# ScalarE's order in the first stage: a slot's statistics parted in two, around the silu and the rows' copy

### What does this kernel compute?

```python
def _L0_xattn_ref(hidden_states, token_ids, Wg, Wu, Wd):
    expert_ids = jnp.minimum(jnp.clip(token_ids, 0, VOCAB - 1) // tokens_per_expert, E - 1)
    for e in range(E):                                    # E = 4, Wg = Wu = Wd = ctx
        g = jax.nn.silu(jnp.einsum('bsd,fd->bsf', hidden_states, Wg[e]))
        u = jnp.einsum('bsd,fd->bsf', hidden_states, Wu[e])
        y = jnp.einsum('bsf,df->bsd', g * u, Wd[e])
        out = jnp.where((expert_ids == e)[..., None], y, out)

x = x + jnp.tanh(g_xattn[0]) * _L0_xattn_ref(_layernorm(x), itok, ctx, ctx, ctx)
x = x + jnp.tanh(g_ffn[0]) * _L0_ffn_ref(_layernorm(x), w_gate, w_up, w_down)
...
```

### What was edited?

In ScalarE's loop the function `measure(j + 4)`, which stood at the end of an iteration, is cut into `middle(j + 4)` (the wait for the gather, and the mean) and `variance(j + 4)`. `middle` now follows `at(j)` at once, ahead of `silu(j + 1)` and `ht(j + 2)`; `variance` follows these two, ahead of `square` and `y(j)`. No instruction is added or dropped, and the other engines' programs stay as they are.

```diff
-                def measure(j):
+                def middle(j):
 
                     act.wait_ge(h_in[j % HR], 16 * (j // HR) + 16)
                     act.wait_ge(h_stats, j)
...
                     own.link(act.activation(centre_h[:, 0:1], both[:, 0:1], ACT.Copy, scale=D ** -0.5))
+
+                def variance(j):
+
+                    both = hmv[:, j % 4, :]
                     own.link(act.activation(unread_h, hin[:, j % HR, :], ACT.Square, scale=D ** -0.5, bias=centre_h[:, 0:1],
                                    accum_out=both[:, 1:2]))
                     act.activation(both[:, 1:2], both[:, 1:2], ACT.Copy, bias=EPS).then_inc(h_stats, 1)
...
                 for j in range(SLOTS):
                     at(j)
+                    if j + 4 < SLOTS:
+                        middle(j + 4)
                     if j + 1 < SLOTS:
                         silu(j + 1)
                     if j + 2 < SLOTS:
                         ht(j + 2)
+                    if j + 4 < SLOTS:
+                        variance(j + 4)
                     if j in TILED and tile_at(j) + 1 < NT:
                         square(tile_at(j) + 1)
                     y(j)
                     if j + 3 < SLOTS:
                         normal_h(j + 3)
-                    if j + 4 < SLOTS:
-                        measure(j + 4)
```

### Where does the old version spend its time?

One profiled execution on the slowest core, in us unless ns is written; L12 is line 12 of the kernel. 1 busy time (PEld: TensorE's weight loads), 2 busy tenths in 40 slices (PEclk: granted clock), 3 DMA queues, 4 the chain that ended last, 5 costly groups with the idle time before them and its releaser, 6 DMA issues.

```text
span 966.8 us, 15023 instructions
## 1 busy us (share of the span) xinstructions
PE 887.5 (92%) x4994; PEld 418.8 (43%) x5010; DVE 636.4 (66%) x1094; ACT 425.5 (44%) x1001; POOL 599.7 (62%) x520
## 2 busy tenths in 40 slices
PE   5998999959999989899999999988999999999981
PEld 4443444424443434444554455334544445454430
DVE  5886969578899887888888887971333334333322
ACT  5767777233555533766666654332211212121100
POOL 4687887448989897887777751124455455554450
PEclk9999999999999999999999999998999999999996
DMA  8499894483334234510004019978999999999978
GB/s 292 151 233 252 207 205 127 113 145 57 64 64 63 55 56 93 212 29 22 23 22 133 21 45 330 341 270 277 331 330 326 336 321 326 334 324 333 260 119 210
DMA packets 130858, 180.17 MB, mean 186 GB/s; under 512 B 75312, under 2 KB 75456, under 8 KB 130400
## 3 DMA queue, kind: packets, MB, share of 16 engines
q1 hardware_dynamic: 114112, 135.43, 46.4%
q0 software_dynamic: 16672, 43.79, 19.8%
HBM read 130.72 MB, written 35.48 MB: 172 GB/s over the span
## 4 chain that ended last, share of the span: by engine, by line
PE 48%; POOL 15%; issue 7%; DVE 6%; DMA 3%; ACT 1%; POOLq 0%; DVEq 0%; ACTq 0%
PE PS L1750 12%; PE PS L1768 8%; PE PS L1574 6%; PE PS L1545 6%; PE PS L1561 6%; POOL ARENA L775 4%; POOL ARENA L768 4%; PE PS L1718 3%; PE PS L386 2%; DMA SLAB<-odd_sum 2%; PE PS L1730 2%; DVE ARENA L1329 1%; PE PS L1508 1%; DVE ARENA L1328 1%; POOL ARENA L763 1%
## 5 line engine op out<-in xcount | busy, mean ns | idle before, releaser
L827 POOL TENSOR_TENSOR ARENA<-ARENA 128x512 f32<-128x512 f32 x128 | 130.4, 1041 | 41.4 <-DVE ARENA L1141 41.4
L1508 PE MATMUL PS<-SLAB,ARENA 128*128 128x512 bf16 x504 | 116.9, 386 | 11.5 <-DVE ARENA L1068 8.5
L1950 ACT ACTIVATE ARENA<-PS,ARENA 128x512 f32<-128x512 f32 x128 | 86.7, 685 | 38.1 <-DVE ARENA L1135 38.1
L1348 DVE TENSOR_TENSOR ARENA<-PS,ARENA 128x384 f32<-128x384 f32 x48 | 26.8, 558 | 104.2 <-ACT ARENA L2050 104.2
L2050 ACT ACTIVATE ARENA<-PS 128x192 f32<-128x192 f32 x48 | 15.9, 331 | 162.9 <-PE PS L1750 162.9
L1363 DVE TENSOR_SCALAR ARENA<-PS,ARENA 96x512 f32<-96x512 f32 x64 | 45.0, 742 | 63.2 <-PE PS L1768 52.8
L860 POOL DMA_INDIRECT ARENA<-rows,idx x64 | 59.7, 933 | 38.6 <-issue 16.8
L1508 PEld LDWEIGHTS PS<-SLAB,ARENA 128*128 128x128 bf16 x512 | 50.0, 99 | 75.7 <-issue 21.2
L1135 DVE TENSOR_REDUCE ARENA<-PS 128x2 f32<-128x1024 f32 x64 | 75.5, 1219 | 8.1 <-PE PS L1545 8.1
L867 POOL DMA_INDIRECT odd_sum<-ARENA,idx x32 | 45.6, 1425 | 56.3 <-DMA odd_sum<-ARENA,idx 55.4
L867 POOL DMA_INDIRECT out<-ARENA,idx x32 | 45.7, 1428 | 51.6 <-DMA out<-ARENA,idx 37.9
(11 more groups left out here) (282 smaller groups left out, 1740.2 us busy)
## 6 DMA issues: line engine op xcount, KB each, us to landing
SLAB<-in_L_ffn_w_gate SPq DMA_DIRECT2D x30, 384.0 KB, 13.1
SLAB<-in_L_ffn_w_up SPq DMA_DIRECT2D x30, 384.0 KB, 15.1
X<-in_L_ffn_w_down SPq DMA_DIRECT2D x14, 768.0 KB, 21.5
SLAB<-in_L_ffn_w_down SPq DMA_DIRECT2D x10, 768.0 KB, 20.3
CT<-in_L_ffn_w_gate SPq DMA_DIRECT2D x16, 384.0 KB, 15.3
CT<-in_L_ffn_w_up SPq DMA_DIRECT2D x16, 384.0 KB, 16.3
X<-in_ctx SPq DMA_DIRECT2D x4, 1024.0 KB, 8.9
XNT<-in_L_ffn_w_gate SPq DMA_DIRECT2D x16, 256.0 KB, 3.7
```

Of the source, the lines that this page charges most:

```text
L827: last = pool.tensor_tensor(prob[s % 4][:, h, :], prob[s % 4][:, h, :], rec[:, s % 4, h:h + 1].to_broadcast([P, D]), ALU.mult)
L1508: last = pe.matmul(bank(b), QT[:, par, k * P:(k + 1) * P], w[:, k, c * D:(c + 1) * D], start=(k == 0), stop=(k == KD - 1))
L1950: last = act.activation(prob[s % 4][:, h, :], bank(2 * (s % 2) + h), ACT.Exp, bias=nmax[:, s % 4, h:h + 1], accum_out=esum[:, s % 4, h:h + 1])
```

### How fast was the old version?

| | |
|---|---|
| time, median of 3 (lowest to highest) | 963.8 us (959.67 to 965.02) |
| the profiled execution | 968.57 us, span 966.8 us, mean granted clock 0.982 |
| busy over the span | PE 887.5 us (92%), DVE 636.4 (66%), ACT 425.5 (44%), POOL 599.7 (62%) |
| 25 to 175 us: busy PE / DVE / ACT / POOL | 143.2 / 121.8 / 107.5 / 117.1 of 150 us |

### Did it help?

Run time went up by 1.9%.

The changed kernel takes 984.1 us (median of 4, 981.99 to 986.78), the kernel before 964.4 us (median of 4, 959.67 to 969.43): a ratio of 1.0187, 95% interval 1.0152 to 1.0222 (the two medians by themselves give 1.0204, inside that interval). The profiled execution took 983.28 us.

A forecast was written before the change was run, and what follows sets the result against it. The prediction took a loop over two iterations, closed by ScalarE's wait for the gather, to bound the first stage: 9.4 us a slot against some 8.4, over 15 slots +16 us, giving 980 us, range 966 to 997.

The forecast's parts named there:

- the wait for a slot's gather directly behind the copy `at`: ScalarE, first stage: the mean waits for gather j+4 right behind `at(j)`, some 4 us ahead of `silu(10)` and `ht(11)`.
- The steady pace: First stage: the stall does not settle, so slots take 9.4 us over 15 slots, against some 8.4 now.
- The loop over two iterations: Gather landing, mean and silu, VectorE's product and quantization, GpSimd to its next gather: 19 to 22.5 us, not settling.
- The last slots and the later stages: Behind the 15 slowed slots: the last slots and the second stage give nothing back of the added time.
- the removed wait for `at`: First stage, TensorE's wait for the copy `at` goes, worth at most about 10 us over the 19 slots.
- The strongest way to the other side: Gathers land in 3.6 us, GpSimd runs ahead, the stall stays within TensorE's slack: 957 us; faster had chance 0.07.

### Why the kernel became slower, and why the prediction was right

**The main cause is the wait for a slot's gather directly behind the copy `at`, ahead of the silu and of the copy `ht`.** The wait added alone to the kernel before, with no work moved, made it 1.42% slower (0.96 to 1.87%), and its slots, from the first second product to the last, took 162.0 us, where the changed kernel's took 162.1 and the old one's 146.0. The whole change with the gathers issued at the front of GpSimd's iteration was 0.44% faster than the kernel before (0.14 to 0.74%), where the change itself was 1.87% slower. So the new places of the mean and of the variance on ScalarE cost nothing that the times show. The prediction named this wait, the way it spreads and, within 4 us, the time. The steady pace that it laid under its sum was wrong, and that the sum still met the time is in part luck ("The size" and "What the sum did not hold").

- *The gather is issued too late for the new place.* In slot 9 of the old kernel the prediction laid the gather's issue (108.66 us) beside the copy `at` (110.00) and its 6.1 us to landing, and forecast a wait of some 4 us. The wait came, and was longer: in the changed kernel ScalarE waited 30.8 us in 7 waits, four of them of 6.0 to 7.8 us. In the longest the gather was issued at 92.10, 1.07 us after `at` had begun, and landed at 99.46. The silu behind it needed nothing from the gather, but ScalarE's order is fixed; the Trainium skill, "PSUM — Partial Sum Buffer", "Engine vs sequencer instructions", calls the queues of ScalarE, VectorE and GpSimd strict FIFO, and the trace agrees, with silu and `ht` run only at 100.45 and 100.94.

- *The loop over two iterations.* The prediction said that each late gather makes the next but one late: landing, mean and silu, VectorE's product and quantization, GpSimd's multiply, power and scatter, then that next gather, forecast at 19 to 22.5 us. The first waits confirm it. They end at 55.81, 76.93 and 99.46 us, two iterations apart each, 21.1 and 22.5 us; of the 22.5, 7.8 us passed to the start of GpSimd's multiply (84.71), 7.4 to the gather's issue (92.10) and 7.4 to the end of the wait. The fourth long wait ends at 129.17, three iterations on. The issue of the gather hung on VectorE through GpSimd's multiply: in the iteration of the gather of 92.10 that multiply had waited 6.7 us for VectorE, which had waited for the silu behind the wait before. With gather and scatter swapped in the changed kernel, which takes a scatter out of the loop, no wait was longer than 3.8 us, and the kernel was at 0.997 of the kernel before (0.9935 to 1.0003).

- *The loop did not hold.* The prediction said that it does not settle. It did, after the fourth long wait. From the second product of slot 2 to that of slot 10, with the long waits, a slot took 10.96 us; in the other seven steps up to slot 15 it took 7.78. Behind the fourth wait the late gathers of 142.89 and 151.85 were there after 3.8 and 3.9 us, where the four of the long waits had taken 5.9 to 7.4, and ScalarE's waits were 1.41 and 2.59 us; no step behind them was longer than 7.99 us:

```profile
142.89 1.41 POOL L676 DMA_INDIRECT ARENA<-in_x,ARENA  x1 [0.30 <-issue]
146.65 0.63 ACT L1855 ACTIVATE ARENA<-ARENA 128x512 bf16<-128x512 f32 x1 [1.41 <-DMA ARENA<-in_x,ARENA]
151.85 1.43 POOL L676 DMA_INDIRECT ARENA<-in_x,ARENA  x1 [0.30 <-issue]
155.71 0.63 ACT L1855 ACTIVATE ARENA<-ARENA 128x512 bf16<-128x512 f32 x1 [2.59 <-DMA ARENA<-in_x,ARENA]
```

This is in part the other way out that the prediction had named, short landings with the stall inside TensorE's slack. Why they were short there was not tried.

- *The size.* Forecast 9.4 us a slot over 15 slots instead of 8.4, +16 us; measured 9.48 instead of 8.39, 16.3 us. The forecast's own sum is looser than it looks: half of 19 to 22.5 is 9.5 to 11.2 us a slot, so 9.4 lies just below its loop, and 15 slots at 9.4 instead of 8.39 give 15 us. The ratio of 1.0187 is some 18 us of 964.4. The last slots and the later stages gave nothing back that differs from their spread.

- *What the sum did not hold.* The loss was not an even pace. Of the first fifteen steps from one second product to the next ten were 7.74 to 7.75 us, as short as TensorE can do them, four were 12.95, 13.38, 15.65 and 14.72 us, and one was 7.99. Above 7.75 the four are 25.7 us: 15.7 us in which TensorE waited for `ht` (3.25, 3.68, 5.09, 3.65), and 9.7 us by which the products and turnings after the waits were longer than the same ones elsewhere. That second part, a lower clock after each idle time, was in no term of the sum. Set against these 25.7 us are the 9.6 us by which the old kernel's fifteen steps exceeded 7.75 each, 5.9 us of them recorded waits for `at`; that leaves the 16 us. So the total came out right because a larger loss, in fewer slots than forecast, was partly paid by the gain: that the terms came so near to the forecast's 16 us is luck. Whether the slow matmuls lie on the path was tried with filling matmuls ahead of the stalls: 2.17% slower than the kernel before (1.59 to 2.76%), no better than without, but stalls moved and a new one came. With the wait alone in the old order the slow matmuls were 3.7 us and the slots as long. So it stays open.

- *The gain of the change.* The prediction took the removed wait for `at` to be worth at most about 10 us. The wait went from 6.8 to 0.9 us. What it brings in time is less: with the gathers early in both, the new order was at 0.9956 and the old at 0.9992 of the kernel before, some 4 us apart. Slot 9, the prediction's example, is a weak one: TensorE turned other rows until 110.72, when its second product began, and the step was 8.00 us instead of 7.75.

- *The strongest way to the other side* in the prediction was that gathers land in 3.6 us and GpSimd runs ahead, so that the stall stays within TensorE's slack. That came of itself only late in the stage, as said above; the gathers landed in a median 5.1 us. It is what an earlier issue brings about: with the gather at the front of GpSimd's iteration the changed kernel was at 0.9956 of the old one, and with the gather ahead of the scatter at 0.9969.

- *Part of the loss is the place, not only the lateness.* With the mean behind silu and `ht` and the gathers left late, ScalarE still waited 20.2 us, yet the kernel was only 0.42% slower (0.10 to 0.73%).

### What carries over to other kernels?

When an operation moves earlier in an engine's order, look up when each of its inputs is issued on the other engines and add the time to landing: here 1.3 us of lead against 6.1 us decided the outcome, and a transfer issued in the iteration before was not early enough. In an in-order engine the price is paid by whatever stands behind the wait, so put the wait behind the work that others need at once, or move the issue first. What counts is how far a single wait goes beyond the slack of the next engine: here 18.6 us in 8 waits of at most 3.8 us cost nothing that could be measured, and 26.5 us in 5 waits of up to 6.8 us cost 1.4%.

### What did the runs show of the hardware?

**TensorE's clock after a stall.** After idle times of 3.25 to 5.09 us on TensorE the same four matmuls took 2.76 to 3.78 us instead of 1.88, and the granted clock of the stretch from 100 to 125 us was 0.86 of full. The old kernel waited up to 1.84 us in these slots, and the four matmuls that follow the second product still took 1.88 us. Yet the length of the idle time alone does not decide. In the old order with earlier gathers, waits of 0.68 and 1.85 us close together were followed by a second product of 5.39 us, where it takes 3.6 to 3.7:

```profile
84.34 0.66 PE L1439 MATMUL PS<-ident,ARENA 128*128 128x128 f32 x4 [0.68 <-ACT ARENA L1817]
86.84 5.39 PE L1468 MATMUL PS<-CT,XNT 128*128 x8 [1.85 <-ACT XNT L1832]
```

And in the old order with the wait alone added, 2.87 us of idle time were followed by a product at full speed, 2.46 us by a slow one:

```profile
78.10 1.98 PE L1449 MATMUL PS<-CT,ARENA 128*128 x4 [2.87 <-ACT ARENA L1820]
147.77 3.33 PE L1449 MATMUL PS<-CT,ARENA 128*128 x4 [2.46 <-ACT ARENA L1820]
```

No run here shows what does decide. The Trainium skill, "TensorE: Matmul & The Clock Gate", "Part 1: The HAM clock gate", names two clocks, 1.2 and 2.4 GHz, the lower one after idling; the slowest of these, 3.78 to 1.88, is a ratio of 2.0 and agrees.

**GpSimd's small power.** The power on 128x1 took a median 2.08 us in the kernel before and 0.58 us in the changed one, with the same operands. In the changed kernel it is short where VectorE stands idle and long where VectorE begins its push at that time:

```profile
104.92 0.56 POOL L685 TENSOR_TENSOR ARENA<-ARENA,neg_half 128x1 f32<-128x1 f32 x1
...
117.43 2.19 DVE L984 SCALAR_TENSOR_TENSOR ARENA<-ARENA,XNT 128x1536 f32<-128x1536 bf16 x1
117.97 2.07 POOL L685 TENSOR_TENSOR ARENA<-ARENA,neg_half 128x1 f32<-128x1 f32 x1
```

VectorE's operation is longer too, 2.19 us where it takes 1.75 alone. The Trainium skill, "GPSIMD Engine Reference", "1. Specifications", says that GpSimd shares its SBUF interfaces with VectorE and that they contend when VectorE has two SBUF inputs; the rows agree. So does the old kernel, where the power beside VectorE's reduction of the weights, which has one input (L969, 59.92 to 61.67), took 0.58 us at 60.46; no run separated it further. It softens stalls like those here: beside an idle VectorE the power and the scatter's issue took 0.57 and 1.06 us, beside a busy one 2.08 and 2.10, so that GpSimd gets through such an iteration sooner.
